# Two-part gate rows stacked on 64 partitions, residual ahead of the gates, zeros behind the third layer left out

## What was changed

The gate rows are kept as two fp32r parts: ScalarE writes the rounded rows to partitions 0 to 31 of `row_pair`, VectorE the rest to partitions 32 to 63. Spreading and bias products take `row_pair` as their moving operand, with selectors and biases stacked twice (the biases as two rounded parts too, split once near the start). The fp32 rows that are stored are copied by ScalarE afterwards. In the third layer the residual is summed into the result banks before the gates are turned, and the zeros ahead of biases go; the up products of units 2 and 3 move behind `turn_rows`. The counts of `keep_busy` change, and the 16 zero matmuls at the end of the third layer go, so that the masked-key matmuls of the last attention come next. The keys of the third layer are saved ahead of the gate rows in the second.

```diff
@@ -113,7 +113,9 @@
-        b2 = {L: sb(f"b2_{L}", [EP, P]) for L in (2, 3)}
+        pick_one = sb("pick_one", [2 * EP, EP], f32r)
+        pick = sb("pick", [2 * EP, 2 * P], f32r)
+        b2pair = {L: sb(f"b2pair{L}", [2 * EP, 2, P], f32r) for L in (2, 3)}
@@ -158,7 +160,9 @@
-        pick64 = ctx_tok[0:EP, 6:8, :].rearrange("p a n -> p (a n)")
+        row_pair = wqpair[0:2 * EP, :, :]
+        rows_hi, rows_lo = row_pair[0:EP, :, :], row_pair[EP:2 * EP, :, :]
+        b2 = {L: ocomb[0:2 * EP, :, :, :].rearrange("p q h c -> p (q h c)")[:, (L - 2) * P:(L - 1) * P] for L in (2, 3)}
@@ -184,8 +188,8 @@
-        key_hi = {1: qst[:, 0, :], 2: wqpair[0:HD, :, :].rearrange("p a n -> p (a n)"), 3: qst[:, 2, :]}
-        key_lo = {1: qst[:, 1, :], 2: kfull[0:HD, :, :].rearrange("p a n -> p (a n)").bitcast(f32r), 3: qst[:, 3, :]}
+        key_hi = {1: qst[:, 0, :], 2: hid_hi[0:HD, 2:4, :].rearrange("p a n -> p (a n)"), 3: qst[:, 2, :]}
+        key_lo = {1: qst[:, 1, :], 2: hid_lo[0:HD, 2:4, :].rearrange("p a n -> p (a n)"), 3: qst[:, 3, :]}
@@ -284,7 +288,11 @@
-            return n % 2 + (6 if n < KV_LN else 0 if n < KV_LN + 2 else 4)
+            return n % 2 + (6 if n < KV_LN + 2 else 4)
+
+        def row_bank(L, hf):
+
+            return hf if L < 2 else 6 + hf
@@ -415,10 +423,11 @@
+                if L == 1:
+                    save_keys(2)
...
-                    save_keys(2)
@@ -731,7 +740,7 @@
-                    mm = pe.transpose(PS[0:EP, 6 + i // 4, (i % 4) * P:(i % 4 + 1) * P], wtab[:, i, :], ident)
+                    mm = pe.transpose(PS[0:EP, row_bank(L, i // 4), (i % 4) * P:(i % 4 + 1) * P], wtab[:, i, :], ident)
@@ -766,13 +775,16 @@
                         pe.wait_ge(M["hid"], kept % 2 + 1)
+                        pe.wait_ge(rt["lo"], NHALF * L + hf + 1)
                     else:
...
                     if glu:
-                        w = pick64[:, entry * P:(entry + 1) * P]
+                        w = pick[:, entry * P:(entry + 1) * P]
                     else:
-                        w = consts[0:EP, C_ID3 + entry:C_ID3 + entry + 1].broadcast_to([EP, P])
-                    pe.matmul(PS[:, gate_bank(glu, kept), :], w, gate_rows[:, hf, :], start=True, stop=True).then_inc(M["spread"], 1)
+                        if first and unit >= 2:
+                            pe.wait_ge(rows_out, NHALF * L + hf + 1)
+                        w = pick_one[:, entry:entry + 1].broadcast_to([2 * EP, P])
+                    pe.matmul(PS[:, gate_bank(glu, kept), :], w, row_pair[:, hf, :], start=True, stop=True).then_inc(M["spread"], 1)
 
@@ -791,28 +803,32 @@
                         key_rest(half)
-                keep_busy(0, (0, 2, 8, 4)[L])
+                if L == 2:
+                    pe.wait_ge(set_dve, 3)
+                    for hf in range(NHALF):
+                        c = slice(hf * HALF, (hf + 1) * HALF)
+                        pe.matmul(PS[:, hf, :], eye[:, :], xhi[:, c], start=True, stop=False, skip_group_check=True)
+                        pe.matmul(PS[:, hf, :], eye[:, :], xlo[:, c], start=False, stop=False, skip_group_check=True)
+                keep_busy(5 if L == 2 else 4 if L == 3 else 0, (0, 2, 6, 6)[L])
+                turn_rows(L)
                 if not glu:
...
                         up(u, 1, 1, u % 2)
-                turn_rows(L)
-                pe.wait_ge(rows_out, NHALF * (L + 1))
                 if L == 0:
                     pe.wait_ge(astep, 1)
+                    pe.wait_ge(kv_out, KV_LN + 2)
+                if L == 2:
+                    pe.wait_ge(set_dve, 8)
                 for u in range(2 if glu else KEPT):
                     spread(u, u // 2, u, first=True)
-                if L == 0:
-                    pe.wait_ge(kv_out, KV_LN + 2)
                 for hf in range(NHALF):
-                    mm = pe.matmul(PS[:, hf, :], zerob[:, 0:P], zerob[:, :], start=True, stop=False, skip_group_check=True)
-                    if not glu:
-                        mm = pe.matmul(PS[:, hf, :], b2[L][:, :], gate_rows[:, hf, :], start=False, stop=False,
-                                       skip_group_check=True)
-                    if L == 2:
-                        pe.wait_ge(set_dve, 3)
-                        for part in (xhi, xlo):
-                            mm = pe.matmul(PS[:, hf, :], eye[:, :], part[:, hf * HALF:(hf + 1) * HALF], start=False, stop=False,
-                                           skip_group_check=True)
+                    if glu:
+                        pe.wait_ge(rows_out, NHALF * L + hf + 1)
+                        mm = pe.matmul(PS[:, hf, :], zerob[:, 0:P], zerob[:, :], start=True, stop=False, skip_group_check=True)
+                    else:
+                        for part in range(2):
+                            mm = pe.matmul(PS[:, hf, :], b2pair[L][:, part, :], row_pair[:, hf, :], start=(L == 3 and part == 0),
+                                           stop=False, skip_group_check=True)
                     mm.then_inc(M["y"], 1)
@@ -850,7 +866,7 @@
-                if L < 3:
+                if L < 2:
@@ -1203,21 +1219,26 @@
                         act.wait_ge(M["y"], u + 1 + UP_AHEAD - KEPT)
+                    elif L == 1 and u == 2:
+                        act.wait_ge(k_saved[2], 48)
                     act.activation(hid_hi[:, kept, :], PS[:, gate_bank(glu, kept), :], ACT.Copy).then_inc(M["hi"], 1)
 
-                early = 2 if glu else KEPT
-                for u in range(early):
+                for u in range(2):
                     unit(u, u // 2, u % KEPT, first=True)
...
                         key_low(half)
-                act.wait_ge(rt["tr"], NHALF * (L + 1))
-                act.activation(gate_rows[:, 1, :], PS[0:EP, 7, :], ACT.Copy).then_inc(rows_out, 1)
+                for hf in range(NHALF):
+                    act.wait_ge(rt["tr"], NHALF * L + hf + 1)
+                    act.activation(rows_hi[:, hf, :], PS[0:EP, row_bank(L, hf), :], ACT.Copy).then_inc(rt["hi"], 1)
+                for hf in range(NHALF):
+                    act.wait_ge(rt["lo"], NHALF * L + hf + 1)
+                    act.activation(gate_rows[:, hf, :], PS[0:EP, row_bank(L, hf), :], ACT.Copy).then_inc(rows_out, 1)
                 for u in range(2 * RING):
-                    if u >= early:
-                        unit(u, u // 2, u % KEPT)
+                    if u >= 2:
+                        unit(u, u // 2, u % KEPT, first=(u < KEPT))
                     if u > 0:
@@ -1470,6 +1491,12 @@
+                for L in (2, 3):
+                    dve.tensor_copy(b2pair[L][:, 0, :], b2[L]).then_inc(set_dve, 1)
+                    dve.wait_ge(set_dve, 2 * L)
+                    dve.tensor_tensor(b2pair[L][:, 1, :], b2[L], b2pair[L][:, 0, :].bitcast(f32),
+                                      ALU.subtract).then_inc(set_dve, 1)
+                dve.tensor_copy(pick_one[:, :], consts[0:2 * EP, C_ID3:C_ID3 + EP]).then_inc(set_dve, 1)
@@ -1567,8 +1594,10 @@
-                dve.wait_ge(rt["tr"], NHALF * L + 1)
-                dve.tensor_copy(gate_rows[:, 0, :], PS[0:EP, 6, :]).then_inc(rows_out, 1)
+                for hf in range(NHALF):
+                    dve.wait_ge(rt["hi"], NHALF * L + hf + 1)
+                    dve.tensor_tensor(rows_lo[:, hf, :], PS[0:EP, row_bank(L, hf), :], rows_hi[:, hf, :].bitcast(f32),
+                                      ALU.subtract).then_inc(rt["lo"], 1)
```

More of the change, by code:

```diff
@@ L227, in build @@
         at_nmd = [sem(f"at_nmd{g}") for g in range(4)]
-        rt = {n: sem("rt_" + n) for n in ("logits", "shift", "exp", "tab", "tr")}
+        rt = {n: sem("rt_" + n) for n in ("logits", "shift", "exp", "tab", "tr", "hi", "lo")}
         rows_out, rows_saved = sem("rows_out"), sem("rows_saved")
@@ L301, in _ @@
             for L in (2, 3):
-                sp.dma_start(b2[L][:, :], t[f"b2_{L}"]).then_inc(ld_route, 16)
+                sp.dma_start(b2[L], t[f"b2_{L}"]).then_inc(ld_route, 16)
             sp.dma_start(br2[:, :], t["br2"].partition_broadcast(P)).then_inc(ld_route, 16)
@@ L1169, in spread_picks @@
             def spread_picks():
-                act.activation(pick64.rearrange("k (e f) -> k e f", e=2 * BY_PE),
-                               consts[0:EP, C_ID3:C_ID3 + 2 * BY_PE].unsqueeze(2).broadcast_to([EP, 2 * BY_PE, P // 2]),
+                act.activation(pick.rearrange("k (e f) -> k e f", e=2 * BY_PE),
+                               consts[0:2 * EP, C_ID3:C_ID3 + 2 * BY_PE].unsqueeze(2).broadcast_to([2 * EP, 2 * BY_PE, P // 2]),
                                ACT.Copy).then_inc(astep, 1)
@@ L1771, in constants @@
     c[:, C_IOTA:C_IOTA + HD] = np.arange(HD)
-    c[:EP, C_ID3:C_ID3 + EP] = np.eye(EP)
+    c[:2 * EP, C_ID3:C_ID3 + EP] = np.tile(np.eye(EP), (2, 1))
     row = np.arange(P) % 32 // HD
@@ L1857, in arrays @@
                                 np.concatenate([i["L2_ffn_Be1"], i["L2_ffn_bs1"][None]])[:, :, None]], 2)
```

(4 more changed lines are left out.)

## The computation

```python
x = x + jnp.tanh(g_xattn[L]) * attention_L(_layernorm(x), ctx_1024, ...)
x = x + jnp.tanh(g_ffn[L]) * ffn_L(_layernorm(x), ...)

def ffn_0(x):      # 32 experts of 64 with silu(gate) * up, top 6 of 40; ffn_1: 16 experts, top 2, and a shared one
    out, _ = jax.lax.scan(body, out0, (gate_up_proj[:E_R], down_proj, routed_w))
    # body: out + we[:, None] * ((silu(x @ Wg.T) * (x @ Wu.T)) @ Wd.T)

def ffn_2(x):      # 31 experts of 128, top 3, a shared expert, biases, and the input added
    h = gelu(x @ W1 + B1)
    acc = acc + g[..., None] * (h @ W2 + B2)
    return shared + routed + x

def ffn_3(x):      # 8 experts of 256, top 2, relu, biases
    h = relu(x @ W1[e] + b1[e]);  ye = h @ W2[e] + b2[e]
```

## Baseline

| what | value |
| --- | --- |
| time before, median of 3 runs | 660.68 us (659.87 to 660.93) |
| time of the profiled execution | 657.71 us |
| its span | 655.9 us |
| mean granted clock of TensorE | 0.949 |
| TensorE busy | 611.8 us (93%) |
| VectorE busy | 484.3 us (74%) |
| ScalarE busy | 358.9 us (55%) |
| GpSimd busy | 201.1 us (31%) |
| TensorE's share of the chain that ended last | 78% |

### One profiled run, no edit

How to read it: one execution, slowest core, us unless ns; L and a number is a source line. 1 busy time by engine, 2 the same in 40 slices (tenths; PEclk the granted TensorE clock), 3 DMA queues, 4 the chain that set the end, 5 groups by cost and what they waited for, 6 DMA issues and landing times.

```text
span 655.9 us, 11543 instructions
## 1 busy us (share of the span) xinstructions
PE 611.8 (93%) x3408; PEld 441.0 (67%) x3408; DVE 484.3 (74%) x1247; ACT 358.9 (55%) x634; POOL 201.1 (31%) x454
## 2 busy tenths in 40 slices
PE   8999999898999879988999899999997999989996
PEld 5784788556676547855666548888775777744785
DVE  6666799968676468988653539999869888565796
ACT  6333455425666444535565228888734565623785
POOL 4211646540002113521120106666530000211462
PEclk9987999978999989999999769999997999997899
DMA  9225999010000017810002046777310000003571
GB/s 290 70 87 166 216 205 205 14 48 3 11 20 3 2 33 180 200 33 2 6 4 74 0 153 207 238 243 242 112 32 2 3 27 3 4 0 109 176 245 58
DMA packets 32526, 61.10 MB, mean 93 GB/s; under 512 B 6434, under 2 KB 21314, under 8 KB 32476
## 3 DMA queue, kind: packets, MB, share of 16 engines
q1 hardware_dynamic: 31900, 59.46, 31.6%
q10 hardware_dynamic: 576, 1.02, 0.5%
HBM read 55.64 MB, written 4.29 MB: 91 GB/s over the span
## 4 chain that ended last, share of the span: by engine, by line
PE 78%; DVE 11%; ACT 5%; issue 3%; DMA 1%; POOL 1%; DVEq 0%; SPq 0%; ACTq 0%
PE PS L744 12%; PE PS L745 12%; PE PS L746 12%; PE PS L1004 5%; PE PS L912 4%; PE PS L987 4%; PE PS L588 3%; PE PS L775 3%; PE PS L984 2%; PE PS L1021 2%; ACT pT L1307 2%; PE PS L960 1%; PE PS L809 1%; DVE qst L1660 1%; PE PS L941 1%
## 5 line engine op out<-in xcount | busy, mean ns | idle before, releaser
L479 POOL TENSOR_TENSOR wpair<-ring,ones_col 128x128 fp32r<-128x128 f32 (+1 forms) x150 | 66.7, 444 | 171.4 <-PE PS L746 104.8
L1307 ACT ACTIVATE pT<-PS 128x512 f32<-128x512 f32 x160 | 92.7, 595 | 45.8 <-PE PS L987 37.4
L1601 DVE TENSOR_TENSOR PS<-PS,qst 128x512 f32<-128x512 f32 x134 | 93.2, 696 | 20.7 <-ACT PS L1200 18.3
L1607 DVE TENSOR_TENSOR hid_lo<-PS,hid_hi 128x512 fp32r<-128x512 f32 x150 | 102.4, 683 | 1.7 <-ACT hid_hi L1206 1.3
L1206 ACT ACTIVATE hid_hi<-PS 128x512 fp32r<-128x512 f32 x150 | 89.2, 594 | 19.7 <-DVE PS L1601 19.4
L744 PE MATMUL PS<-xhi,wpair 128*128 128x512 f32 x204 | 85.5, 419 | 0.5 <-DVE PS L1589 0.4
L745 PE MATMUL PS<-xlo,wpair 128*128 128x512 f32 x204 | 83.4, 409 | 0.0
L746 PE MATMUL PS<-xhi,wpair 128*128 128x512 f32 x204 | 83.1, 407 | 0.0
L481 POOL TENSOR_TENSOR wpair<-ring,wpair 128x128 fp32r<-128x128 f32 (+1 forms) x150 | 76.8, 512 | 11.8
L1200 ACT ACTIVATE PS<-PS,ring 128x512 f32<-128x512 f32 x88 | 58.3, 662 | 30.3 <-PE PS L746 29.4
L987 PE MATMUL PS<-qst,kz 128*128 128x256 f32 x256 | 64.6, 337 | 2.9 <-ACT pT L1307 2.9
(11 more groups left out here) (236 smaller groups left out, 1101.3 us busy)
## 6 DMA issues: line engine op xcount, KB each, us to landing
qst<-gates SPq DMA_DIRECT2D x44, 512.0 KB, 4.9
qst<-gates SPq DMA_DIRECT2D x46, 256.0 KB, 5.7
ring<-in_mlp SPq DMA_DIRECT2D x48, 128.5 KB, 3.1
ring<-in_glu SPq DMA_DIRECT2D x27, 192.0 KB, 5.7
kz<-keys SPq DMA_DIRECT2D x36, 96.0 KB
keys<-qst SPq DMA_DIRECT2D x6, 512.0 KB, 3.6
qst<-kfull SPq DMA_DIRECT2D x96, 4.0 KB
wq<-in_wq SPq DMA_DIRECT2D x3, 256.0 KB, 3.5
```

Of the source, the lines that this page charges most:

```text
L479: pool.tensor_tensor(wpair[:, pair, 0, c], w, ones, ALU.mult).then_inc(M["wstep"], 1)
L1307: act.activation(pT[:, w % 8, :], PS[:, 2 + w % 2, :], ACT.Exp, scale=sc).then_inc(A["p"], 1)
L1601: dve.tensor_tensor(o, src, row, ALU.mult).then_inc(M["hid"], 1)
L1607: dve.tensor_tensor(hid_lo[:, kept, :], PS[:, gate_bank(glu, kept), :], hid_hi[:, kept, :].bitcast(f32), ALU.subtract).then_inc(M["lo"], 1)
```

## Forecast, written ahead of the run

TensorE was taken to bound the expert stages and the passage between routing and steady run. Gains of 6 us (third layer), 4 (last), 3 (first two) and 2.5 (zero matmuls) sum to 15.5 us: 645.5 us, range 639 to 652.

## Timing with the edit

Change in run time: -3.0%.

The changed kernel takes 641.01 us (median of 4 runs, 639.50 to 641.67) beside 660.63 us before. The ratio is 0.9701, with a 95% interval of 0.968 to 0.9723.

What follows compares the result with a forecast made beforehand.

Steps and rivals of the forecast that it cites:

- eight rounded products take 3.4 us: Third layer's passage from routing to steady run: four gate and four bias products, 0.43 us each at low clock, 3.4 us.
- 8 were forecast: Third layer's passage, 11.43 us from first gate matmul to steady run: 8 us less, before waits for loaded gates.
- 4.9 were: Last layer's passage, 8.28 us from 598.93 to 607.21: the same count gives 3.4 us, before 1 us of waiting.
- the new serial steps (rounding, subtracting, copying) take little: Third layer's passage: about 0.6 us each on ScalarE and VectorE, taking little because two products are moved there.
- Waits for loaded gates: Start of the steady run: TensorE reaches the first loaded gate early, waiting about 2 us (third layer), 1 us (last).
- Net gains of 6 and 4 us: Passages of the third and last layers: gains of 6 us and 4 us after waits for loaded gates.
- Three microseconds for the first two layers: Gate matmuls of the first two layers: 3 us gained for both, savings partly spent in three serial steps.
- The 16 zero matmuls at the end of the third layer: Ahead of the last attention: removing these 3.45 us gains 2.5 us, bounded by the layer norm behind them.
- The forecast's way to the other side: Clock low longer where zeros were, 4 us gate wait at each steady run: 662.5 us; slower given 0.03.

## Afterwards

### Why the prediction came out as it did

The change took the kernel from 660.63 to 641.01 us; 645.5 us was forecast, with a range of 639 to 652. (660.68 less the forecast sum of 15.5 is 645.18; the 0.3 us have no term.) The direction is right and the time close, but the clock, the largest single cause, was not among the forecast's terms for the gain, and the sum is close in part by luck: the last two layers gained 3.9 us more than forecast and the 16 zero matmuls 0.5 us more, the first two layers 2.0 us less.

- The main cause. Before the change, the passage between routing and the steady run of the last two expert parts held fp32 gate and bias products over 32 partitions, 8.1 and 7.4 us of them with only residual or zeros between. While they ran TensorE's granted clock went from 1.00 to 0.50 (2.4 to 1.2 GHz), in the third layer from about 381.3 to 391.6 us, with TensorE busy the whole time, in the last from about 603.2 to 610.0 us. After the change the gate products are a quarter and the bias products half of the passes, over 64 partitions, and the clock stays at 1.00 there. These two expert parts became 8.5 and 5.4 us shorter, 13.8 of the 16.1 us between the two traces.
- How that splits. Of the 8.5 us, 1.1 us are ahead of the passage: the third layer's routing ran at half clock in the trace before and not in the one after, which also differs between kernels that are alike up to there. Counted from the first gate product to the end of the part, the two parts together took 148.3 us before and 135.7 us after. With the products of the last two layers alone put back to fp32 they took 143.7 us (the kernel 647.91 us), and the clock fell to 0.50 in both. With as many rounded passes as fp32 has, over 64 partitions, they took 138.2 us and the clock stayed at 1.00 (643.10 us). With the same passes over 32 partitions they took 144.3 us and the clock fell to 0.50 in both (649.15 us). So about 2.5 us are the passes, and 5.6 to 6.2 us the clock, which goes with the 32 partitions and not with fp32. The other 4.6 us of the 12.6 are put down to residual, zeros and order in the slow passage. That is a difference, as no run had them back beside products over 32 partitions; the trace of before shows 3.3 us of residual and zeros in the third layer and 0.9 us of zeros in the last, mostly at half clock, and at full clock putting them back made the two parts 0.7 us shorter by the same count, which is no cost.
- The step that failed: that eight rounded products take 3.4 us "at the low clock of this passage". The low clock was taken as given, but it came with the products: the passage's first 3.1 us, from 378.20 us on, ran at full clock before too. At full clock gates and biases took 2.35 us from 377.60 to 379.95, and the two microseconds at half clock at the head of the steady run went too. From the first gate product to the steady run it was 2.65 us in place of 11.43, 8.8 us less where 8 were forecast, and in the last layer 2.65 in place of 8.28, 5.6 us less where 4.9 were.
- That the new serial steps (rounding, subtracting, copying) take little in the third layer, as two up products stand ahead of the gates: right. TensorE had no wait in front of the first gate product, where it had waited 0.68 us before.
- Waits for loaded gates of about 2 us in the third layer and 1 us in the last: right in kind, smaller in size in the third. VectorE waited 2.22 us for the first one, but TensorE only 0.93 and 0.30 us for it and for the next weights, and 0.78 and 0.39 us in the last. With residual and zeros put back behind the gates, which start the run later, TensorE had no such wait left in the third layer, and the part was not longer for it. Net gains of 6 and 4 us were forecast, 8.5 and 5.4 measured.
- Three microseconds for the first two layers: wrong. The two parts together gained 1.0 us. With their gates alone put back to fp32 they took 146.4 us (the kernel 639.63 us), in the midst of the 145.1 to 147.5 us of the six kernels that keep the rounded ones, so the short products earned nothing that can be seen. The loads took what they saved: with rounded gates the DMA queue of the first part was at 97.6% instead of 95.1%, a gate load took 7.7 us to land instead of 5.9, and TensorE got a wait of 1.9 us for weights. The step missed was that memory traffic is all but full there. Where the 1.5 us of the first part come from was not isolated; part may be clock, whose mean from 54 to 70 us was 0.68 before, 0.89 after and 0.79 with the fp32 gates back.
- The 16 zero matmuls at the end of the third layer: 2.5 us forecast, 3.0 measured. Putting them back took the stretch from the third layer's result to the last attention from 7.40 to 10.37 us, while the kernel's median rose by only 1.2 us, within its spread. Without them the clock still was at 1.00 from 466 to 476 us.
- The forecast's way to the other side, a clock that stays low where the zeros were and waits of 4 us at each run, did not come. But in the trace with the 16 zeros put back, waits of 1.13 and 0.40 us at the start of the last run were followed by a stretch at half clock, from about 595.7 to 599.1 us, and that part took 1.9 us longer than in the changed kernel, whose instructions there are the same.

What the sum over the stretches leaves is small and goes both ways. The time from the result to the first attention input was 8.95 us before and 7.51 after in the second layer, 7.40 and 8.95 in the third, and it changed in the same range between kernels that are alike there.

The Trainium skill says in "TensorE: Matmul & The Clock Gate", section "What's actually happening", that the clock depends on how busy the engine has recently been. If busy is what the profile counts, this case's trace does not agree: TensorE was busy 8.03 of 8.03 us, from 381.60 us before the change, at a granted clock of 0.50. In the section "Why this matters for your kernels" of the same page it says that one matmul over 32 partitions takes the same time as one over 128. Between 32 and 64 the runs agree as long as the clock holds, 3.97 and 3.91 us for sixteen; they differ once the clock falls, 3.41 and 1.86 us for eight.

Open: the runs over 64 and 32 partitions also differ in that the latter lack the low parts, so how many partitions are needed, and whether their values play a part, was not tried. Nor was fp32 over 64 partitions.

### What to carry to other kernels

A row of matmuls over few partitions is judged by the granted clock in its own stretch, before its length is counted: where the clock falls in it, replacing or widening the narrow products can make what follows faster as well, as it did here. Stacking rounded high and low parts on twice the partitions gave two gains at once here, a quarter of the passes and a clock that held. Where loads already fill the DMA engines, a shorter start of a stage can be given back as waits; look at the DMA share behind the passage before it is counted as gain. And a stretch of one trace is compared with the same stretch of several kernels that are alike in it, before a microsecond of difference is believed.

### What the runs showed of the hardware

- TensorE's clock fell to 0.50 while it was busy without a gap, in products over 32 partitions, fp32 or rounded alike (from 378.9 us with fp32 products since 375.60, from about 381.6 us with rounded ones since 377.99); with as many passes over 64 partitions it stayed at 1.00. A short row did not do it: two fp32 products over 32 partitions, 1.98 us from 241.36 us in the second layer of the kernel before, left it at 1.00 from 239 to 252 us.
- Narrow products are not the only thing that goes with a fall: with the 16 zeros put back the clock was at 0.50 from about 595.7 to 599.1 us in products over 128 partitions, after waits of 1.13 and 0.40 us.
- One fp32 product of 512 columns over 32 partitions took as long as four rounded passes (3.80 us for four, 3.91 us for sixteen passes).
- Six matmuls of 0.23 us and more, put back in front of a wait for a load, did not make the part longer (89.40 and 89.83 us from the first gate product).
